# Order of the opening loads and of one group's deviations in an eight-core, two-layer transformer kernel

**Profile.** The page is one execution under the profiler, slowest core; times in us unless marked ns, Lnnn a source line. Parts: engine busy times, 40 slices in busy tenths (PEclk is TensorE's granted clock), DMA queues, the critical chain, the costliest instruction groups (busy, mean ns, idle before and its releaser), DMA issues.

```text
span 3457.0 us, 62161 instructions; the slowest of 8 cores (3418.7 to 3457.0 us)
## 1 busy us (share of the span) xinstructions
PE 2956.4 (86%) x18542; PEld 1422.4 (41%) x18848; DVE 2156.8 (62%) x3096; ACT 1751.4 (51%) x3134; POOL 449.5 (13%) x413
## 2 busy tenths in 40 slices
PE   4877777786799999997878888888887899999998
PEld 2334444443344444443323444444444444444443
DVE  3565566667468565651588777777774367675642
ACT  3667655555445443330415777777785344343421
POOL 0111398984000000000000000000000000000000
PEclk9978798887899999998897899999999999999999
DMA  7555466665645464648100000000111445464645
GB/s 202 165 168 163 119 193 184 185 180 164 223 161 165 162 198 153 207 146 238 42 1 7 8 8 8 1 8 2 26 63 68 151 142 177 140 219 141 201 152 189
DMA packets 121820, 443.38 MB, mean 128 GB/s; under 512 B 15264, under 2 KB 15520, under 8 KB 121120
## 3 DMA queue, kind: packets, MB, share of 16 engines
q1 hardware_dynamic: 81808, 292.57, 25.2%
q0 software_dynamic: 39696, 146.82, 15.1%
HBM read 395.16 MB, written 58.72 MB: 131 GB/s over the span
## 4 chain that ended last, share of the span: by engine, by line
PE 54%; DVE 16%; issue 12%; ACT 9%; DMA 6%; POOL 1%; DVEq 1%; ACTq 0%; SPq 0%; another core or an unknown queue 0%; POOLq 0%
PE PA L589 8%; PE PB L823 6%; PE PA L530 6%; PE PB L782 6%; PE PA L823 6%; DVE mx L1269 6%; PE PA L782 5%; PE PA L611 5%; PE PB L555 5%; ACT E L1015 3%; ACT sil L1062 3%; PE PB L523 2%; DVE rm L1452 2%; DVE tgb L1481 2%; PE PB L648 1%
## 5 line engine op out<-in xcount | busy, mean ns | idle before, releaser
L1015 ACT ACTIVATE E<-PA 128x512 bf16<-128x512 f32 (+3 forms) x1664 | 883.5, 577 | 409.9 <-PE PA L611 188.9
L1269 DVE TENSOR_REDUCE mx<-PB 128x2 f32<-128x1024 f32 (+3 forms) x780 | 883.9, 1157 | 237.7 <-PE PB L555 167.1
L611 PE MATMUL PA<-Vp,E 128*128 128x65 bf16 x6272 | 452.9, 203 | 83.0 <-DVE OQ L1292 40.8
L611 PEld LDWEIGHTS PA<-Vp,E 128*128 128x128 bf16 x6272 | 385.4, 104 | 283.8 <-issue 153.2
L782 PE MATMUL PB<-xT,WGU 128*128 128x512 bf16 x2006 | 451.0, 384 | 12.3 <-DVE HP L1492 5.4
L589 PE MATMUL PA<-QA,KA 65*128 65x512 bf16 (+1 forms) x832 | 344.5, 434 | 71.7 <-ACT E L1015 61.5
L555 PE MATMUL PB<-KA,QA 64*128 64x512 bf16 (+3 forms) x780 | 320.2, 411 | 51.4 <-DVE mx L1269 47.1
L589 PE MATMUL PA<-QB,KB 128*128 128x512 bf16 (+1 forms) x761 | 278.3, 379 | 73.2 <-ACT E L1015 63.5
L555 PE MATMUL PB<-KB,QB 64*128 64x512 bf16 (+3 forms) x780 | 322.3, 413 | 0.0
L530 PE MATMUL PA<-actT,WQK 128*128 128x512 bf16 x940 | 298.0, 410 | 19.1 <-issue 4.8
L782 PEld LDWEIGHTS PB<-xT,WGU 128*128 128x128 bf16 x2048 | 201.5, 99 | 259.2 <-issue 28.5
(11 more groups left out here) (166 smaller groups left out, 3273.5 us busy)
## 6 DMA issues: line engine op xcount, KB each, us to landing
WGU<-wgu_t SPq DMA_DIRECT2D x254, 512.0 KB, 3.8
WD<-wd_t SPq DMA_DIRECT2D x128, 512.0 KB, 3.6
win<-wg POOLq DMA_DIRECT2D x64, 512.0 KB, 5.2
win<-wu POOLq DMA_DIRECT2D x64, 512.0 KB, 4.7
win<-wd POOLq DMA_DIRECT2D x64, 512.0 KB, 5.0
X<-x SPq DMA_DIRECT2D x8, 2048.0 KB, 13.0
wgu_t<-wtr POOLq DMA_DIRECT2D x64, 256.0 KB, 3.2
wd_t<-wtr POOLq DMA_DIRECT2D x32, 256.0 KB, 2.7
```

The lines of the kernel that those rows point to most:

```text
L611: mm = pe.matmul(OV[:, j, 0:65], E[t % NE][:, j * 128:(j + 1) * 128], V4[:, kt, 2 * c + hl, 0:65], start=(kt == 0 and j == 0), stop=last, ...
L1015: act.activation(E[t % NE][:, c0:512], RB[bank_of["S", t]][:, c0:512], AF.Exp, scale=0.125).then_inc(S["exp"], 1)
L1269: dve.tensor_reduce(mx4[:, qt, :, ch], ps[:, :, 0:w], AXX, ALU.max).then_inc(S["aread"], 1)
```

**Timings so far.**

| what | before |
|---|---|
| median of 3 runs | 3477.74 us (3462.05 to 3485.07) |
| profiled execution, its own time | 3458.74 us |
| span of its slowest core (core 4) | 3457.0 us |
| spans of all cores | 3418.7 to 3457.0 us |
| granted TensorE clock, mean of core 4 | 0.923 |
| TensorE busy | 2956.4 us (86%) |
| VectorE busy | 2156.8 us (62%) |
| ScalarE busy | 1751.4 us (51%) |
| GpSimd busy | 449.5 us (13%) |
| first 45 us: TensorE busy, share of the DMA engines' time | 4.53 us, 0.92 |

**Computes.**

```python
# x: (8, 2048, 1024); 16 heads of 64; FFN inner width 4096
x = x + attn_a(layernorm(x))     # causal, with its own layer norm (gamma, beta) and w_qkv
x = x + ffn(layernorm(x))        # activations and weights rounded to integers, silu(gate) * up, down
x = x + attn_b(layernorm(x))     # full attention, w_qkv, w_proj, b_proj
x = x + ffn(layernorm(x))        # the same FFN weights

def attn_a(x):
    xn = (x - mean) * rsqrt(var + eps) * gamma + beta
    q, k, v = split(xn @ w_qkv.T)
    return softmax(causal(q * d**-0.5 @ k.T)) @ v
```

**Patch.** SyncE asks for gamma and beta ahead of x. The first 512 tokens come as four transfers of 128 tokens, each with a semaphore of its own (`xt0` to `xt3`); the statistics of each tile wait for its own transfer, and GpSimd's first weight load waits for the last of the four. The later waits on `xld0` count one transfer less. On ScalarE the deviations of group 1 stand ahead of the copies of the first projection (`take(0, 0, 0, ...)`), in both attentions.

```diff
 # ScalarE, attn(causal)
                 if causal:
                     ln_deviations(0, 0)
                 evict(0)
+                ln_deviations(f, 1)
                 take(0, 0, 0, OB[0])
-                ln_deviations(f, 1)
                 evict(1)
 # VectorE, ln_statistics(f, g, j)
-                if j == 0:
+                if f == 0 and g == 0:
+                    dve.wait_ge(S["xt%d" % j], 16)
+                elif j == 0:
                     dve.wait_ge(S[("xlb%d" if f else "xld%d") % g], 64 if f and g < 2 else 16)
 # VectorE, at the end of each attention
-                        dve.wait_ge(S["xld%d" % (tt // 4)], 48)
+                        dve.wait_ge(S["xld%d" % (tt // 4)], 48 if tt else 32)
...
-                            dve.wait_ge(S["xld%d" % (tt // 4)], 32)
+                            dve.wait_ge(S["xld%d" % (tt // 4)], 32 if tt else 16)
 # GpSimd
-            pool.wait_ge(S["xld0"], 16)
+            pool.wait_ge(S["xt3"], 16)
             weights_v(True)
 # SyncE
-            load_x(x_in, 0, 2)
             ln_v(True)
+            for j in range(4):
+                sp.dma_start(X[:, j * D:(j + 1) * D], x_in[j * 128:(j + 1) * 128, :]).then_inc(S["xt%d" % j], 16)
+            load_x(x_in, 1, 2)
             sp.wait_ge(S["wv"], 16)
             load_x(x_in, 2, 4)
```

More of the change, by code:

```diff
@@ L42 @@
     "qm0", "qm1", "qm2", "qm3", "sB", "exp", "pv", "rec", "norm", "otTr", "otEv",
-    "xst", "xld0", "xld1", "xld2", "xld3", "xlb0", "xlb1", "xlb2", "xlb3", "otT", "otA",
+    "xst", "xt0", "xt1", "xt2", "xt3", "xld0", "xld1", "xld2", "xld3", "xlb0", "xlb1", "xlb2", "xlb3", "otT", "otA",
     "wprj", "bpj", "badd", "prM", "prX",
```

**Effect.** Change in run time: -0.38%.

| | before | with the change |
|---|---|---|
| median, 23 runs each | 3482.79 us | 3466.32 us |
| lowest run | 3458.04 us | 3445.85 us |
| ratio | | 0.9962, 95% interval 0.9946 to 0.9978 |
| profiled execution, span of the slowest core | 3457.0 us (core 4) | 3519.5 us (core 0) |

The change makes the kernel 0.38% shorter (0.22 to 0.54%): 13 us of 3482.8, with an interval of 8 to 19.

A forecast was written before the change was run, and what follows sets the result against it. TensorE, 86% busy, was taken to set the end, waiting in a serial chain in the first 75 us. Attention A's 8.5 plus attention B's 2, about 10.5 us off 3477.7, gave 3467 us, range 3449 to 3481.

The forecast's parts named there:

- Beta's wait goes: Attention A's start: with gamma and beta asked for first, the 13.4 us that TensorE waits for beta's transfer disappear.
- Four transfers give 4 us at the first turn: Attention A's start: four small transfers let statistics run while x still lands, taking 4 us off the first turn.
- The order gives the 2.6 us gap in attention A: Attention A: deviations ahead of the copies remove the 2.6 us that TensorE sat before the second turn.
- The values begin near 41 us: Attention A: the values could begin about 19 us earlier, near 41 instead of 60.04 us.
- Group 2 lands near 51 us, so that 8 to 9 us stay: Attention A: group 2's x lands near 51 us, its deviations come about 57.5; 8 to 9 us stay, not 19.
- TensorE then stalls after the fourth value tile: Attention A's values: TensorE stalls after four tiles, behind group 2's deviations, and goes on near 58.5 us.
- In attention B 2 us at most: Attention B: the reordered deviations act there too, with 2 us at most.
- The way to a slower kernel: Prologue: shifted start gives nothing after group 2's stall, lower clock, later stages line up worse; 3490 us; slower by over 1%: 0.02.
- What was saved passes on to the end: After the prologue: everything later starts earlier by the same amount, as loads follow loop positions and TensorE sets the end.

**Why the prediction was right, and where two of its terms were off.**

The prediction was 3467 us, 10.5 us off the kernel before; the measured medians are 3482.79 us before and 3466.32 us with the change, ratio 0.9962 (0.9946 to 0.9978), 13 us. The time and the direction were right, the time partly by luck: of its two terms the one for attention A was too large (8.5 us) and the one for attention B too small (2 us), and the errors cancelled.

**The main cause.** The kernel is shorter in two prologues, the stretches at the start of each attention in which four groups of 512 tokens (0 to 3) are normalised, turned and projected. A group's deviations are ScalarE's last step before its tokens can be normalised, so they serve as the mark of progress here. In attention A the copies of the first turned tiles waited for beta, 4 KB asked for behind 4 MB of x: 33.9 us from issue to landing before, 2.5 us after (core 4); the first copy starts at 22.4 instead of 39.5 us (medians of the eight cores, as all times here where no core is named). That moves the start of the values by 20.9 us, of which group 3's deviations keep 5.3 us (95.3 to 90.0). In attention B the stretch from the first copy to group 2's deviations falls from 26.4 to 20.1 us, 6.3 us. Together 11.6 us, inside the measured 8 to 19. With gamma and beta moved alone the kernel measured 0.9941 (0.9914 to 0.9967); its group 3's deviations came 8.9 us earlier than before, more than with the whole change, and attention B was as before. With the order on ScalarE changed alone it measured 0.9972 (0.9938 to 1.0005), had B's 6.3 us, and 4.3 us at group 3's deviations in A. These 4.3 us do not add to the 8.9: with gamma, beta and the order together it was 8.0.

**Beta's wait goes: right.** Predicted were 13.4 us. With gamma and beta moved alone the first copy came 12.7 us earlier (26.8). The prediction put the wait down to beta's place behind the loads of x; that is not all of it. On core 4, before, gamma (asked for just ahead of beta) landed at 19.9 us and the second load of x at about 21 us (an estimate from the median, 14.5, and the shorter, 11.2, of the two loads' times to landing), beta only at 38.4, when the weights of the values, asked for by GpSimd at 15.32, had landed too (36.5). What held beta in between is not shown; being asked for first was enough to end it. The Trainium skill, "DMA: Bandwidth & Descriptors", section "Queues, rings and completion order", says that each DMA engine takes the descriptors of one ring in ring order and goes round between the rings of several issuers packet by packet. The trace agrees in so far as beta landed after 2.5 us when nothing large stood ahead of it; the order in its ring alone does not give the 17 us between x and beta.

**Four transfers give 4 us at the first turn: right in size, wrong in use.** The deviations of group 0 came at 17.9 instead of 21.5 us. But without the split, and with gamma, beta and the order as in the change, group 3's deviations came at 87.3 us, 2.7 us earlier than with it. The prediction had seen that an earlier start ends in the wait for group 2; it had not seen that it makes that wait longer. The Trainium skill, "Perfetto Trace Analysis", section "DMA Optimizations", says that splitting transfers may let some start sooner and help the whole when the DMA engines are generally idle. The trace agrees with the first part: the first statistics began at 9.6 us, and at 15.2 in the kernel without the split. The condition of the second was not met in front of group 2's landing, where the engines' share was 0.98 (core 4, 52 to 56 us), and the earlier start was lost there.

**The order gives the 2.6 us gap in attention A: it gave more.** The values began 4.2 us earlier with the order changed alone.

**The values begin near 41 us: right,** 39.3 measured.

**Group 2 lands near 51 us, so that 8 to 9 us stay: the step that failed in attention A.** Measured: its statistics begin at 55.3 us, its deviations at 61.4 (predicted 57.5), TensorE goes on at about 62.5 (predicted 58.5). At group 2's deviations 5.9 us are left (67.3 to 61.4), at group 3's 5.3. The prediction took the landing from the kernel before, where no FFN weights were asked for while group 2's load ran. With the values 21 us earlier, their copies and the magnitudes between them are earlier too; each magnitude frees a buffer, and GpSimd loads the next FFN weights at 44.8 and 47.5 us in place of 65.7 and 67.9, in the middle of group 2's transfer. When these loads waited for group 2, its statistics began at 51.3 us, and group 3's deviations came at 85.6 us, 9.7 us earlier than in the kernel before: about the predicted 8 to 9. Of the 4.0 us between 55.3 and 51.3, 3.1 are the weight loads' (17.4 us from the issue of group 2's load to the statistics with them, 14.4 without); the rest lies in an issue 0.8 us earlier, at 37.0 us, which the held loads cannot have moved. So the mechanism (a cap by the landing) was right, and some 3 us of the cap are a collision that the change brings about. The packet by packet turns between the rings that the Trainium skill states, on the page "DMA: Bandwidth & Descriptors" in the section named above, fit this; the runs show only that the loads cost group 2 these 3.1 us. One reading of the prediction was off without weight in its sum: it had the DMA engines full until about 57 us, but their share was 0.02 from 56 to 60 us.

**TensorE then stalls after the fourth value tile: right.** It sat 15.4 us. With group 2's deviations put behind the eighth value copy the gap fell to 3.0 us; the time came back mostly as a wait for FFN weights and for the turn, and 1.7 us were won.

**In attention B 2 us at most: the second step that failed, a term a third of its size.** It was 6.3 us. The prediction gave no reason for the 2 us; the gap that it had read in attention A was 2.6 us. In B ScalarE had another function's table loaded, so behind the copies stood a table load of 1.28 us, the deviations and the normalising of 2.98 us, and TensorE sat for 4.80 us on core 4, 4.3 us in the median. The rest goes with the clock: the turn behind the gap fell from 5.1 to 4.5 us, and the time from the start of the values to group 2's deviations from 5.6 to 4.2 (4.3 + 0.6 + 1.4 = 6.3). The stretches of core 4, first before, in the second turn, then with the change:

```profile
core 4: us, PE busy (x) PEld busy (x) DVE busy (x) ACT busy (x) POOL busy (x), PEclk, DMA share, GB/s
...
1661.00:1666.00 5.00, 3.73 (x30) 2.62 (x31) 4.69 (x11) 3.25 (x6) 0.00 (x0) 0.52 0.00 0
```

```profile
core 4: us, PE busy (x) PEld busy (x) DVE busy (x) ACT busy (x) POOL busy (x), PEclk, DMA share, GB/s
1641.00:1645.00 4.00, 2.37 (x28) 1.44 (x25) 3.79 (x9) 3.53 (x7) 0.00 (x0) 1.00 0.00 0
```

After 4.8 us of idleness TensorE turned the tiles at a granted clock of 0.52, close to the lower level of 1.2 GHz; without the gap it did so at 1.00, 2.4 GHz. The other cores show the same: 0.50 to 0.60 in this turn and 0.63 to 0.91 in the first values behind it before, 1.00 in both on all eight with the change, and 1.00 again with the order changed alone; with gamma and beta moved alone, where the gap stayed (4.0 us), the turn stayed at 5.1 us. The Trainium skill, "ScalarE: Activation LUTs", section "What ACT_TABLE_LOAD costs", gives 1283 ns for the load and about 2.66 us with a drain. The trace agrees with the first, 1.28 us; the second is not what this trace shows, where the next function starts 1.30 us after the load began (1657.24 after 1655.94), and the measurement decides.

**The way to a slower kernel, a lower clock in the denser prologue and 3490 us, did not come.** On core 4 the second turn of attention A ran at a granted clock of 0.50 before (54 to 60 us) and at 0.98 with the change (34 to 39 us).

**What was saved passes on to the end: in keeping with the result, not shown by itself.** It can be followed to the first exponential of attention A, which comes at 198.2 us before, 194.2 with the change, 189.0 with gamma and beta moved alone and 188.4 with the weight loads held. Behind that it cannot: from the first exponential of attention B to the last the stage took from 874 to 921 us on the cores of these two kernels, by the granted clock, so 12 us cannot be seen through it in one trace. The intervals of the change and of the five kernels measured beside it overlap. In particular it is not shown that gamma and beta alone, or the held weight loads, make a faster kernel than the change; only their prologue in attention A is ahead. Moving gamma and beta alone also measured some 20 us (12 to 30), more than the 9 us that its prologue shows, and this remains open.

**What to carry to other kernels.**

Small operands that gate a first copy are asked for ahead of bulk loads on the same queue: one moved line gave more at group 2 than the three parts of this change together (9.4 against 5.9 us). When an engine is made to start earlier, list the loads that its progress sets free, and see whether they fall into the transfer that ends the next wait; here they gave back 3 us. An instruction list in program order is read for what stands in front of the one step that the busiest engine waits for, table loads included, and each place where the same code runs is priced from its own rows, and beside the other parts of the change: the same two lines were worth 6.3 us in one attention, and in the other 4.3 us alone and nothing once gamma and beta came first.

**What the runs showed of the hardware.**

- Two loads of 512 KB issued into a running 2 MB load on another queue (at 44.8 and 47.5 us, against none before 51.7) made that load 3.1 us longer from its issue to the first use of its data (17.4 against 14.4 us), at 327 to 346 GB/s for all of the core's transfers.
- Behind a pause of 4.8 us (core 4) the next turn ran at a granted clock of 0.52; without the pause it had 1.00. Removing a wait of 4.3 us (median) thus gave 2.0 us more than the wait itself in the 11 us behind it.
